# Key tables with a tile of parts for every unit, key tables and residual written out without loops

## The edit

Three things change. `batches` emits every round as straight-line code and no longer opens a hardware loop, so all its callers (the key-table block and the residual block) have constant addresses and constant semaphore counts. The parts of the key tables get one tile for each of the 8 units, in place of 4 shared by turns, and ScalarE's wait for stores goes, with the increment that opened it. The four semaphores for finished stores become one, on which SyncE waits once, at the end of the block. The products' PSUM tile and the tile for the rest keep four buffers.

```diff
--- before.py
+++ after.py
@@ -724,27 +724,14 @@
                 mm.then_inc(s_fx, 1)
 
 
-def batches(engine, unroll, stages, count=B):
-
-
-    lag = max(lag for lag, _ in stages)
-    lead = -(-lag // unroll) * unroll
-
-    def rounds(first, last, base):
-        for r in range(first, last):
-            for late, stage in stages:
-                c = r - late
-                if base is None and not 0 <= c < count:
-                    continue
-                if base is None:
-                    stage(c, c % unroll, c // unroll)
-                else:
-                    stage(base * unroll + c, c % unroll, base + c // unroll)
-
-    rounds(0, lead, None)
-    with engine.Fori(0, (count - lead) // unroll) as base:
-        rounds(lead, lead + unroll, base)
-    rounds(count, count + lag, None)
+def batches(unroll, stages, count=B):
+
+    lag = max(late for late, _ in stages)
+    for n in range(count + lag):
+        for late, stage in stages:
+            c = n - late
+            if 0 <= c < count:
+                stage(c, c % unroll, c // unroll)
 
 
 def load_query_tables(sp, dram, tile, done, h):
@@ -774,13 +761,13 @@
     U = 4
     with ExitStack() as ctx:
         gps = ctx.enter_context(nc.psum_tensor("gps", [96, U, IB, GB * P], F32))
-        parts = ctx.enter_context(nc.sbuf_tensor("gparts", [96, U, 3, IB, GB * P], BF16))
+        parts = ctx.enter_context(nc.sbuf_tensor("gparts", [96, UNITS, 3, IB, GB * P], BF16))
         rest = ctx.enter_context(nc.sbuf_tensor("grest", [96, U, IB, GB * P], F32))
         FX, GS = keep["FX"], keep["GS"]
         s_mm, s_hi, s_rest, s_mid = (ctx.enter_context(nc.semaphore(n)) for n in (
             "g_ready", "g_high", "g_rest", "g_middle"))
         s_low = [ctx.enter_context(nc.semaphore(n)) for n in ("g_low_by_vector", "g_low_by_gpsimd")]
-        s_st = [ctx.enter_context(nc.semaphore(f"g_stored{k}")) for k in range(U)]
+        s_st = ctx.enter_context(nc.semaphore("g_stored"))
         s_go = ctx.enter_context(nc.semaphore("stores_begun"))
         block = ctx.enter_context(nc.Block())
         FOR_POOL = IB // 2
@@ -796,45 +783,44 @@
                                        :, bass.ds(g * (U * GB) + k * GB, GB), i, :], start=True, stop=True)
                 mm.then_inc(s_mm, 1)
 
-            batches(pe, U, [(0, product)], UNITS)
+            batches(U, [(0, product)], UNITS)
 
         @block.scalar
         def _(act):
             def high(u, k, g):
                 act.wait_ge(s_mm, u + 1)
-                act.wait_ge(s_st[k], g * 48 + 48)
-                act.activation(parts[:, k, 0], gps[:, k], ACT.Copy).then_inc(s_hi, 1)
+                act.activation(parts[:, u, 0], gps[:, k], ACT.Copy).then_inc(s_hi, 1)
 
             def middle(u, k, g):
                 act.wait_ge(s_rest, u + (U + 1))
-                act.activation(parts[:, k, 1], rest[:, k], ACT.Copy).then_inc(s_mid, 1)
-
-            batches(act, U, [(0, high), (1, middle)], UNITS)
+                act.activation(parts[:, u, 1], rest[:, k], ACT.Copy).then_inc(s_mid, 1)
+
+            batches(U, [(0, high), (1, middle)], UNITS)
 
         @block.vector
         def _(dve):
             def subtract_high(u, k, g):
                 dve.wait_ge(s_hi, u + 1)
                 dve.wait_ge(s_low[1], u + 1)
-                dve.tensor_tensor(rest[:, k], gps[:, k], parts[:, k, 0], ALU.subtract).then_inc(s_rest, 1)
+                dve.tensor_tensor(rest[:, k], gps[:, k], parts[:, u, 0], ALU.subtract).then_inc(s_rest, 1)
 
             def low(u, k, g):
                 dve.wait_ge(s_mid, u + 1)
-                dve.tensor_tensor(parts[:, k, 2, FOR_POOL:], rest[:, k, FOR_POOL:], parts[:, k, 1, FOR_POOL:],
+                dve.tensor_tensor(parts[:, u, 2, FOR_POOL:], rest[:, k, FOR_POOL:], parts[:, u, 1, FOR_POOL:],
                                   ALU.subtract).then_inc(s_low[0], 1)
 
             dve.sem_inc(s_rest, U)
-            batches(dve, U, [(0, subtract_high), (1, low)], UNITS)
+            batches(U, [(0, subtract_high), (1, low)], UNITS)
 
         @block.gpsimd
         def _(pool):
             def low(u, k, g):
                 pool.wait_ge(s_mid, u + 1)
-                pool.tensor_tensor(parts[:, k, 2, 0:FOR_POOL], rest[:, k, 0:FOR_POOL], parts[:, k, 1, 0:FOR_POOL],
+                pool.tensor_tensor(parts[:, u, 2, 0:FOR_POOL], rest[:, k, 0:FOR_POOL], parts[:, u, 1, 0:FOR_POOL],
                                    ALU.subtract).then_inc(s_low[1], 1)
 
             pool.sem_inc(s_low[1], U)
-            batches(pool, U, [(0, low)], UNITS)
+            batches(U, [(0, low)], UNITS)
 
         @block.sync
         def _(sp):
@@ -849,17 +835,14 @@
                         sp.wait_ge(s_low[1], u + (U + 1))
                     sp.sem_inc(s_go, 1)
                     sp.dma_start(rows[:, part, :, bass.ds(g * (U * GB * P) + k * GB * P, GB * P)],
-                                 parts[:, k, part]).then_inc(s_st[k], 16)
+                                 parts[:, u, part]).then_inc(s_st, 16)
 
             load_query_tables(sp, dram, keep["TT"], keep["s_tt"], 0)
             load_key_tables(sp, dram, keep)
-            for k in range(U):
-                sp.sem_inc(s_st[k], 48)
-            batches(sp, U, [(0, store)], UNITS)
+            batches(U, [(0, store)], UNITS)
             sp.wait_ge(keep["s_tt"], 16 * 2 * 3)
             sp.wait_ge(keep["s_tk"], 16 * 2 * 3)
-            for k in range(U):
-                sp.wait_ge(s_st[k], 48 + 48 * UNITS // U)
+            sp.wait_ge(s_st, 48 * UNITS)
 
 
 def attention_block(nc, dram, keep):
@@ -1407,7 +1390,7 @@
                 sp.dma_start(ON[96:96 + NF, k:k + 2], dram["evT"].rearrange("f (b n) -> f b n", b=B)[
                     :, bass.ds(b, 2)]).then_inc(s_in[k // 2], 16)
 
-            batches(sp, U, [(0, load)])
+            batches(U, [(0, load)])
 
         @block.vector
         def _(dve):
@@ -1440,7 +1423,7 @@
             dve.sem_inc(s_on, 2)
             dve.sem_inc(s_st, U)
             dve.sem_inc(s_ag, U * IB)
-            batches(dve, U, [(0, scale), (3, store), (2, aggregate), (1, spread)])
+            batches(U, [(0, scale), (3, store), (2, aggregate), (1, spread)])
 
         @block.scalar
         def _(act):
@@ -1451,7 +1434,7 @@
                                ACT.Copy).then_inc(s_hc, 1)
 
             act.sem_inc(s_hc, 2)
-            batches(act, U, [(0, copy)])
+            batches(U, [(0, copy)])
 
         @block.tensor
         def _(pe):
@@ -1471,7 +1454,7 @@
 
             pe.sem_inc(s_h, U)
             pe.wait_ge(s_sel, 1)
-            batches(pe, U, [(0, spread_inverses), (1, project)])
+            batches(U, [(0, spread_inverses), (1, project)])
 
 
 def experts_block(nc, dram, keep):
```

## The computation

```python
h = _L0_tok_ref(x, quantum_params, post_w, post_b)          # ev (16*512 x 6) @ post_w.T + post_b
h = h + _L0_attn_ref(_layernorm(h), Wq, bq, ..., Wo, bo)     # 12 heads of 16
h = h + _L0_ffn_ref(_layernorm(h), slot_params, scale, ...)  # 8 experts, 4 slots each
...
def _L0_attn_ref(...):
    scores = einsum('bhid,bhjd->bhij', q, k)
    scores = scores + einsum('bhid,ijhd->bhij', q, pos_k)
    scores = scores + einsum('ijhd,bhjd->bhij', pos_q, k)
    attn = softmax(scores / sqrt(D * 3.0))
    out = einsum('bhij,bhjd->bhid', attn, v)
    return out.reshape(Bx, Sx, EMB) @ Wo + bo
```

## Baseline

| | |
|---|---|
| median of 3 runs | 1668.38 us (1653.83 to 1670.83) |
| profiled execution | 1665.33 us, span 1663.5 us |
| granted TensorE clock, mean of the span | 0.901 |
| busy: TensorE, VectorE, ScalarE, GpSimd | 80%, 68%, 51%, 60% |
| instructions | 50388 |
| key-table block | about 199 to 240 us of the span |
| attention block | about 240 to 1484 us |
| residual block | about 1484 to 1551 us |

### One profiled run, no edit

How to read it: one execution, slowest core, us unless ns; L and a number is a source line. 1 busy time by engine, 2 the same in 40 slices (tenths; PEclk the granted TensorE clock), 3 DMA queues, 4 the chain that set the end, 5 groups by cost and what they waited for, 6 DMA issues and landing times. The chain is left out here.

```text
span 1663.5 us, 50388 instructions
## 1 busy us (share of the span) xinstructions
PE 1334.6 (80%) x16340; PEld 989.6 (59%) x16340; DVE 1131.8 (68%) x2755; ACT 841.8 (51%) x1668; POOL 990.0 (60%) x1006
## 2 busy tenths in 40 slices
PE   5100523799999999999989989899998998959677
PEld 3000311477767777776767767677676776747446
DVE  1889652677777777677767767677676776735653
ACT  0010342366767676666757657576675763422331
POOL 7868130277667677666767757677666776740630
PEclk9999755699999999999999999999999999975685
DMA  3400169987878878787887968779786882012004
GB/s 91 101 4 0 22 179 332 285 269 222 252 234 242 268 220 266 209 263 219 248 247 206 280 184 251 224 215 276 204 269 188 238 272 70 25 42 61 9 1 152
DMA packets 266821, 305.24 MB, mean 183 GB/s; under 512 B 27820, under 2 KB 259540, under 8 KB 266510
## 3 DMA queue, kind: packets, MB, share of 16 engines
q1 hardware_dynamic: 264594, 301.37, 61.7%
q0 software_dynamic: 2048, 1.18, 0.5%
HBM read 156.33 MB, written 146.12 MB: 182 GB/s over the span
## 5 line engine op out<-in xcount | busy, mean ns | idle before, releaser
L1125 POOL TENSOR_TENSOR X<-X,mx 128x512 f32<-128x512 f32 x768 | 793.4, 1040 | 425.6 <-DVE mx L1254 425.2
L1192 ACT ACTIVATE PT<-TU 128x512 f32<-128x512 f32 x768 | 459.0, 598 | 97.8 <-PE TU L1308 75.3
L1308 PE MATMUL TU<-ident,X 128*128 128x128 f32 x3072 | 471.6, 276 | 9.7 <-POOL X L1125 8.8
L1186 ACT ACTIVATE UK<-UP 128x384 f32<-128x384 f32 (+1 forms) x688 | 301.8, 439 | 323.7 <-PE UP L1277 322.6
L1308 PEld LDWEIGHTS TU<-ident,X 128*128 128x128 f32 x3072 | 373.6, 142 | 110.8 <-POOL X L1125 25.5
L1216 DVE TENSOR_TENSOR XQ<-BI,XQ 128x512 f32<-128x512 f32 x480 | 332.0, 692 | 72.2 <-PE BI L1289 34.6
L1254 DVE CUSTOM_DVE_ANT_1 X<-SC,XQ 128x512 f32<-128x512 f32 x384 | 263.0, 686 | 156.7 <-PE SC L1300 144.9
L1300 PE MATMUL SC<-FX,gB 96*128 96x512 bf16 x768 | 304.7, 397 | 29.1 <-issue 29.1
L1289 PE MATMUL BI<-FX,TT 96*128 96x64 bf16 (+1 forms) x4608 | 302.9, 220 | 30.3 <-DVE XQ L1216 25.3
L1254 DVE CUSTOM_DVE_ANT_0 X<-SC,XQ 128x512 f32<-128x512 f32 x384 | 260.4, 685 | 91.5 <-PE SC L1300 86.9
L1289 PEld LDWEIGHTS BI<-FX,TT 96*128 96x128 bf16 x4608 | 240.8, 107 | 104.7 <-DVE XQ L1216 102.5
(11 more groups left out here) (214 smaller groups left out, 821.0 us busy)
## 6 DMA issues: line engine op xcount, KB each, us to landing
ubD_scratch<-UK SPq DMA_DIRECT2D x192, 384.0 KB, 4.9
XQ<-ubD_scratch SPq DMA_DIRECT2D x192, 384.0 KB, 5.7
ubD_scratch<-UK SPq DMA_DIRECT2D x192, 256.0 KB, 4.3
XQ<-ubD_scratch SPq DMA_DIRECT2D x192, 256.0 KB, 4.1
gB<-gD_scratch SPq DMA_DIRECT2D x96, 96.0 KB
gB<-gD_scratch SPq DMA_DIRECT2D x96, 64.0 KB
out_dram<-OUT SPq DMA_DIRECT2D x16, 384.0 KB, 3.3
gD_scratch<-gparts SPq DMA_DIRECT2D x24, 192.0 KB, 3.1
```

Source lines behind the costliest of these rows:

```text
L1125: pool.tensor_tensor(X[:, s % XR, :], X[:, s % XR, :], mx[:, s % XR:s % XR + 1].to_broadcast([P, S]), ALU.subtract).then_inc(s_sh, 1)
L1186: act.activation(UK[:, v // UG % UR, v % UG, cols], UP[:, cols], ACT.Copy).then_inc(s_uc, 1)
L1192: act.activation(PT[:, u % PR, :], TU[:, u % TB_, :], ACT.Exp, scale=SCALE).then_inc(s_ex, 1)
L1308: mm = pe.transpose(TU[:, u % TB_, jb * P:(jb + 1) * P], X[:, u % XR, jb * P:(jb + 1) * P], ident[:])
```

## A guess before measuring

The prediction took the key-table stage to be bound by its stores' drain and the residual by TensorE; 3 us off the key tables and nothing off the residual gave 1,668 - 3 = 1,665 us, range 1,653 to 1,671.

## Timing with the edit

Faster: a run takes 1.3% less time than it did.

The changed kernel takes 1641.30 us (median of 4 runs, 1639.09 to 1647.00) against 1668.42 us before (also 4 runs, 1653.83 to 1670.83). The medians are 27 us apart, which is 1.6%; the ratio estimated from the runs is 0.9873, 95% interval 0.9831 to 0.9914, or 1.3%. The forecast was 1,665 us, within 1%. The profiled execution took 1640.61 us, its span is 1638.8 us.

What follows compares the result with a forecast made beforehand.

Steps and rivals of the forecast that it cites:

- some 12 us of ScalarE's waits: Key-table stage: three ScalarE waits removed, 9.03 + 0.83 = 9.9 us and some 2 of the first, so 12 us could go.
- only 1 to 4 us come off: Key-table stage: it ends with the stores, 2.27 us per unit, not the arithmetic, so 1 to 4 us are won.
- slack in the transfers from 216 to 224 us: Key-table stage: only 0.65 of the transfer engines' time is used there; stores queued earlier might fill part, winning 1 to 4 us.
- writing out the residual's loop wins nothing: Residual stage: TensorE is busy 48.00 of 48 us, written-out and mostly looped batches take 3.45 us each; gain zero.
- the sum: Whole kernel: 1,668 - 3 = 1,665 us, from gains in the key-table and residual stages only.
- two short stages: Key-table stage (199 to 240 us) and residual stage: claimed as the only places where the change acts.
- the full gain of the key tables: Key-table stage: if the claim about the stores' drain is wrong, the full 12 us give 1,656 us, still within 1%.
- code that arrives late: Residual stage: straight-line code arriving later costs 1 us on each of 16 batches, about 1,684 us; slower by over 1%: 0.04.

## Review

### Why the prediction was wrong

**What the change does in its own stages was read right.** The prediction said that the key-table stage ends with its stores, so that of some 12 us of ScalarE's waits only 1 to 4 us come off. The arithmetic now ends at 219.9 us, GpSimd then idles 18.70 us, and the next block opens 1.85 us earlier. Only the place was another: the prediction expected earlier stores to fill slack in the transfers from 216 to 224 us, where their share stayed (0.65 and 0.63), and they filled it from 224 to 232 us (0.76 and 1.05). It said that writing out the residual's loop wins nothing, since TensorE is full there at a granted clock of 0.50: a round is 3.45 us before and after.

**The step that failed is the sum.** The prediction said that the change acts in two short stages, and added their gains to a time in which all else stood still. It gave no reason for leaving attention out. The low end of the range (1,653 us) was about what the full gain of the key tables would have given. It named code that arrives late only as a loss in the residual. Attention, whose code the diff does not touch, went from 1251.7 to 1230.7 us. That is 21.0 us of the 24.7 us between the two profiled spans.

**The main cause is TensorE's wait at the back edge of its loop over attention's heads, where the loop jumps from its end to its start.** Its compare-and-branch took up to 5.5 us each time, 30.5 us in sum, before the change, and 14.1 us after. A head is 64 steps on TensorE, and the jump lies at step 48. The three steps around it fell by 22.8 us over ten heads, and all other steps of these heads by 2.3 us together. Of the 22.8 us, 16.4 are the waits themselves; the rest fits work that ran slower at a lower granted clock near the waits (0.61 us for a score of 0.39). Taking the edge away shows that this is the gain: with TensorE's head loop written out, the kernel before takes 1618.52 us and the changed one 1613.07 us. Moving it shows the same: with the back edge four steps earlier they take 1634.15 and 1631.83 us. Of the 27 us measured, 2 to 5 us are then left for everything else that the change does.

**The wait is for code; that the code stands in line behind attention's own transfers fits the traces, but is in part argued.** At a long edge the transfer engines moved only data for the first 2.4 us that TensorE stood at the branch; then one 16 KB packet of code passed, and TensorE went on. With the jump at step 48 the engines' share of busy time in the 2.5 us ahead of it was 0.95 to 1.06 in the kernel before, and the waits came to 30.5 us in sum; with the jump at step 44 it was 0.44 to 0.59, and the waits came to 3.6 us. Two things are open in this. Moving the jump also moved it in the code, so that the code packet before the one at the jump started some 3 us further ahead of it; what this lead gave and what the slack gave was not separated. And the traces show when a packet starts, not when it was asked for. The Trainium skill ("Runtime: NRT & Kernel Launch", "Instruction fetch mechanics") says that code comes in 16 KiB blocks over a queue of the sequencer's own, and that a taken branch whose target lies outside the two blocks at hand waits for such a fetch; the trace agrees, with a packet of 16 KB on a queue other than the data's at the edge. The Trainium skill ("DMA: Bandwidth & Descriptors", "Queues, rings and completion order") also says that each transfer engine goes round its queues packet by packet. By that alone one would expect a code packet beside a full data queue to pass soon; here it started up to 3.1 us after TensorE had reached the branch. The measurement decides, and what held the packet back that long is not shown.

**Why the change made the waits shorter stays open.** With the loops written out alone, and the buffers and waits for stores kept, the waits sum to 22.2 us in the run that was profiled and the kernel takes 1647.66 us, between before (30.5 us, 1663.69 us on that chip) and after; that is the larger part of the gain. One more TensorE instruction ahead of attention, which puts the loop at the instruction count that it had before, leaves the changed kernel at 16.8 us of waits and 1641.67 us, so the place by count is not it. Full transfer engines are not it by themselves: in the 2.5 us ahead of the branch their share is 0.90 to 1.10 after the change, much as before. SyncE's issues are not it by themselves either: in the kernel before the store ahead of the branch is issued 1.60 us ahead of it at an edge that waits 4.93 us, and 1.59 us ahead at one that waits 1.79 us. One thing goes along with the long waits: in the traces of four kernels with the jump at step 48, SyncE issues the next store within 0.1 us of the branch at all nine edges that wait 3.7 us or longer, but also at ten of the 27 others, so this is not enough either. One and the same kernel has short edges (1.5 to 1.8 us in the first four heads) and long ones (3.8 to 5.5 us in the next five), and its runs spread from 1648 to 1672 us on one chip (17 runs), while with the head loop written out they stayed within 6.4 us (4 runs). So what the change altered is how often the packet comes late; which part of it does that, and through what, is not shown. The tiles alone, with the loops kept, were not tried.

**It could have been seen ahead.** The profile before had 29.1 us of "issue" idle (the engine waits for nothing that the profile shows) before the score matmul, on the engine that bounds attention, in nine pieces of up to 5.3 us. In this kernel such waits moved by 16.4 us with a change that does not touch their code, and a sum that leaves them fixed can be off by as much as their size.

### What to carry to other kernels

Look for "issue" idle time on the engine that sets the pace, and count it: one piece for each time that a hardware loop jumps back is a sign that the engine waits for its own code at the back edge. Look then at the duration of the branch itself. In this case a change elsewhere moved that wait by 1% of the kernel's time. Try the edge of a long loop at another place, first where the transfer engines have slack (four steps earlier made the kernel before 29.5 us faster), or write the loop out (45 us). To learn what a change itself is worth, compare both kernels with that edge taken away.

### What the runs showed of the hardware

- With the transfer engines full (0.90 to 1.15), a 16 KB packet of code started up to 3.1 us after TensorE had reached the branch, and the branch took 0.5 to 5.5 us. With the branch four steps earlier (0.42 to 0.61) the packet started 3.1 to 4.1 us ahead of it, and the branch took 0.34 to 0.47 us.
- Only TensorE pays here: ScalarE and VectorE jump back over the same heads in 0.05 and 0.06 us. A turn of their loops has 367 and 353 instructions in the trace, one of TensorE's 2,811.
- A wait of 4.79 us on TensorE goes with slower work: the granted clock is 1.00 up to it and 0.67 over it in the mean, and the score behind it takes 0.61 us. Behind a wait of 0.91 us the first score takes 0.39 us, but then the clock falls too, to 0.52 over the next steps, and the second score takes 0.61 us.
- The mix stage, also untouched, was 2.3 us shorter after the change because of the clock: the windows of its first part, before and after, have a granted clock of 0.50 and 0.66.

```profile
1624.10:1640.30 16.20, 13.47 (x98) 12.79 (x100) 1.75 (x4) 4.05 (x11) 0.00 (x0) 0.50 0.01 2
```

```profile
1602.30:1616.20 13.90, 11.19 (x98) 10.61 (x100) 1.76 (x4) 4.05 (x11) 0.00 (x0) 0.66 0.01 2
```
